# Turning the first x ahead of the key weights, in an attention and feed-forward kernel on eight cores

## The edit

The load of the first x goes ahead of the load of the key weights. Its statistics and power go ahead of the key weights' statistics, its scaling ahead of their scaling, and its turn ahead of their turn. The query weights' statistics and `beta` go behind the key weights' turn. The warm-up has 26 waves for 30; the waves behind `beta` (1) and the turn of the first x (3) become 1 behind that turn and 2 behind the turn of the key weights. The wait for the identity moves to the turn of the first x. In ORDER only the first 22 letters of the first string differ.

```diff
--- before.py
+++ after.py
@@ -78,9 +78,9 @@
 HSLOTS = 3
 MAX_SLOTS = 4
 FIRST_ON_DVE, FIRST_ON_ACT = (0, 1), (2, 3)
-WARM_WAVES = 30
-
-WAVES_AFTER = {("beta",): 1, ("xturn", 0, 1): 3}
+WARM_WAVES = 26
+
+WAVES_AFTER = {("xturn", 0, 1): 1, ("wturn", "wk"): 2}
 
 
 PARTS_OF_KEYS = ["q"] + list(range(NT))
@@ -171,11 +171,11 @@
             return steps + [("band", which, n) for n in range(PARTS)]
         return steps + [("bands", which)]
 
-    loads = [("w_load", "wk"), ("x_load", 0), ("w_load", "wq"), ("xqp_load",), ("x_load", 1), ("w_load", "wv"), ("x_load", 2)]
+    loads = [("x_load", 0), ("w_load", "wk"), ("w_load", "wq"), ("xqp_load",), ("x_load", 1), ("w_load", "wv"), ("x_load", 2)]
     loads += [("rows_load",)] + [("x_load", j) for j in range(3, NT)]
-    keys = [("wstat", "wk"), ("stats", 0), ("rstd", 0), ("wscale", "wk"), ("first_scale",), ("wturn", "wk")] + normal(1)
+    keys = [("stats", 0), ("rstd", 0), ("wstat", "wk"), ("first_scale",), ("wscale", "wk")] + turned(0) + [("wturn", "wk")] + normal(1)
     for j in range(NT):
-        keys += turned(j) + (normal(j + 2) if j + 2 < NT else []) + projected(j)
+        keys += (turned(j) if j else []) + (normal(j + 2) if j + 2 < NT else []) + projected(j)
     queries = [("wstat", "wq"), ("beta",)] + normal("q") + [("wscale", "wq"), ("wturn", "wq")] + turned("q") + projected("q")
 
     values = [("wstat", "wv"), ("wscale", "wv"), ("wturn", "wv")]
@@ -210,7 +210,7 @@
 
 
 ORDER = (
-    "lklllkkqkqkllllqqkqqkkkkklvkkkkkkqqqqqkklvqqqkklkkkkkkvkllkkkmevkkkkkkvmkekkkkkkkkmekkkkkkvkmmekkkmk",
+    "llllkkkkkkkkllqqllqqqqkkklvkkkkkkqqqqqkklvqqqkklkkkkkkvkllkkkmevkkkkkkvmkekkkkkkkkmekkkkkkvkmmekkkmk",
     "kmkmeekkkkkkkmmmkmseksemvvsmmsmppsmvkvmsemvsesvmmmsmvvmvmempspevsevmmmmpsmppsmsmkkspsmmpmspppmsmpsmv",
     "esvpmvmmvvmmvmmpmvvpvmvmmvvmmvvmvffmvmmevvfmmmmmvfvfsmsmmsfmspesmpsmmspmssvmsvpfsmspsmspsmspsmspsmsp",
     "msspmssvmmmesmspmsepsmspsmsvmesvvesmppsmpsmmpssfpmsfmffpmsfmsmfsmfmsspmsmpfmsfmsespfesfmfsmespsmspsm",
@@ -1072,7 +1072,6 @@
                 u = unit_of.get(step)
                 if kind == "wturn":
                     name = step[1]
-                    pe.wait_ge(eye_loaded, 16)
                     pe.wait_ge(w_scaled, NC * (number["wscale", name] + 1))
                     bank = own_bank(step)
                     for c in range(NC):
@@ -1089,7 +1088,9 @@
                     waves(WAVES_AFTER.get(step, 0))
                 elif kind == "xturn":
                     _, which, c = step
-                    if which != 0 and c == 0:
+                    if which == 0 and c == 0:
+                        pe.wait_ge(eye_loaded, 16)
+                    elif c == 0:
                         pe.wait_ge(scaled, number["scale", which] + 1)
                     bank = own_bank(step)
                     if which == "q":
```

## The computation

```python
def _layernorm(x, axis=-1, eps=1e-05):
    ...
    return (x - m) / jnp.sqrt(v + eps)
...
    x = x + _L0_attn_ref(_layernorm(x, axis=-1), wq, wk, wv, wo)          # causal softmax attention
    x = x + _L0_ffn_ref(_layernorm(x, axis=-1), W_r, W_k, W_v, mu_r, mu_k) # sigmoid(r) * (relu(k)**2 @ W_v.T)
```

## Baseline

| | |
|---|---|
| median of 3 runs | 322.17 us (321.0 to 323.82) |
| the profiled execution | 321.6 us; its slowest core spans 319.9 us, the others 318.1 to 319.1 |
| granted TensorE clock | 1.000 on all cores |
| busy, share of the span | TensorE 93%, VectorE 77%, ScalarE 67%, GpSimd 23% |
| chain that ended last | TensorE 61%, VectorE 19%, ScalarE 7%, issue 7%, DMA 3% |

### One profiled run, no edit

The page is one execution under the profiler, slowest core; times in us unless marked ns, Lnnn a source line. Parts: engine busy times, 40 slices in busy tenths (PEclk is TensorE's granted clock), DMA queues, the critical chain, the costliest instruction groups (busy, mean ns, idle before and its releaser), DMA issues.

```text
span 319.9 us, 12210 instructions; the slowest of 8 cores (318.1 to 319.9 us)
## 1 busy us (share of the span) xinstructions
PE 296.8 (93%) x5210; PEld 178.8 (56%) x5210; DVE 246.4 (77%) x527; ACT 214.4 (67%) x309; POOL 72.7 (23%) x190
## 2 busy tenths in 40 slices
PE   8969999999989998999899999899999999989985
PEld 8735545556656565444464445444554466667763
DVE  4796999889999999976789977788876467553342
ACT  1334434467464225699888889887999998888813
POOL 5289978322111000001100021001300221220110
PEclk9999999999999999999999999999999999999999
DMA  6935963411025000000000100000000000001000
GB/s 150 304 121 201 304 222 116 162 48 45 2 69 152 2 0 5 2 2 2 6 3 2 34 3 2 4 2 2 6 2 3 2 4 8 20 4 27 11 18 16
DMA packets 9592, 16.72 MB, mean 52 GB/s; under 512 B 1572, under 2 KB 4628, under 8 KB 9508
## 3 DMA queue, kind: packets, MB, share of 16 engines
q1 hardware_dynamic: 9236, 15.80, 15.5%
q0 software_dynamic: 160, 0.08, 0.1%
q10 hardware_dynamic: 144, 0.07, 0.1%
HBM read 8.20 MB, written 0.53 MB: 27 GB/s over the span
## 4 chain that ended last, share of the span: by engine, by line
PE 61%; DVE 19%; ACT 7%; issue 7%; DMA 3%; POOL 2%; SPq 0%; POOLq 0%; DVEq 0%; ACTq 0%
PE ctx_ps L1221 17%; DVE row_max L929 16%; PE banks L1056 12%; PE banks L1119 9%; PE banks L1158 9%; PE banks L1139 5%; ACT probs L790 4%; PE banks L1269 3%; DMA early<-core_wq 3%; PE banks L1102 1%; PE banks L1288 1%; PE banks L1171 1%; DVE shared L990 1%; POOL shared L677 1%; ACT shared L749 1%
## 5 line engine op out<-in xcount | busy, mean ns | idle before, releaser
L929 DVE TENSOR_REDUCE row_max<-banks 128x1 f32<-128x512 f32 x288 | 179.4, 682 | 32.6 <-PE banks L1158 23.2
L790 ACT ACTIVATE probs<-banks,pow_out 128x1008 f32<-128x1008 f32 (+3 forms) x118 | 115.6, 1026 | 17.5 <-PE banks L1056 15.9
L1056 PE MATMUL banks<-queries,keys 64*64 64x126 f16 (+3 forms) x1856 | 62.4, 238 | 5.2 <-ACT probs L790 1.9
L1158 PE MATMUL banks<-keys,queries 64*64 64x512 f16 (+3 forms) x704 | 58.8, 357 | 5.5 <-DVE row_max L929 2.5
L1221 PE MATMUL ctx_ps<-probs,values 128*32 128x126 f32 (+3 forms) x1304 | 57.7, 308 | 0.5 <-issue 0.5
L1056 PEld LDWEIGHTS banks<-queries,keys 64*64 64x64 f16 x1856 | 34.7, 106 | 37.7 <-ACT probs L790 12.7
L790 ACT ACTIVATE shared<-banks,pow_out 128x1008 f32<-128x1008 f32 (+2 forms) x46 | 47.3, 1063 | 7.1 <-PE banks L1056 7.0
L1221 PEld LDWEIGHTS ctx_ps<-probs,values 128*32 128x32 f32 x1304 | 31.7, 109 | 16.1 <-issue 9.5
L1158 PEld LDWEIGHTS banks<-keys,queries 64*64 64x64 f16 x704 | 19.9, 104 | 31.0 <-DVE row_max L929 13.0
L1139 PE MATMUL banks<-wvT,shared 128*128 128x256 f32 x128 | 34.5, 398 | 0.2 <-DVE row_max L929 0.2
L714 POOL TENSOR_SCALAR_AFFINE_SELECT probs<-probs 62x126 f32<-62x126 f32 x44 | 12.8, 292 | 86.1 <-ACT probs L790 86.1
(11 more groups left out here) (129 smaller groups left out, 261.8 us busy)
## 6 DMA issues: line engine op xcount, KB each, us to landing
keys<-halves SPq DMA_DIRECT2D x24, 256.0 KB, 2.5
values<-core_x SPq DMA_DIRECT2D x8, 512.0 KB, 6.6
shared<-core_xqp SPq DMA_DIRECT2D x1, 640.0 KB, 12.2
queries<-ctx_sb SPq DMA_DIRECT2D x2, 288.0 KB, 2.5
shared<-core_xq SPq DMA_DIRECT2D x4, 126.0 KB
out<-shared SPq DMA_DIRECT2D x4, 126.0 KB
keys<-core_key_rows SPq DMA_DIRECT2D x12, 32.0 KB
queries<-core_query_rows SPq DMA_DIRECT2D x1, 288.0 KB, 13.5
```

The source lines that it names most:

```text
L790: nc.scalar.activation(probs(step[1:])[:, :, 0:w], banks[:, first:first + 2, 0:w], ACT.Exp, scale=pow_out[:, 5:6]).then_inc(probs_ready, 1)
L929: nc.vector.reduce_max(row_max[R, g][:, e, n, c:c + 1], bank, AXX).then_inc(max_done, 1)
L1056: last = nc.tensor.matmul(out[head_rows(half, 64), e, at:at + width_of(R) - first], keys_of(g, h, e, P * kb + 64 * half, 64), by_run(queri ...
L1158: last[e] = nc.tensor.matmul(out[e][head_rows(x, 64), at:at + w], queries_of(g, x, e, slice(RS * r, RS * (r + 1))), keys_of(g, x, e, T * c ...
```

## Expected

The query branch, not TensorE, was taken to bound the kernel where the change acts, its turn staying at 21.01 us. Sum 0 us, perhaps 0.3 us either way from earlier transfers: 322.1 us, range 320.6 to 324.4.

## On the chip

Change in run time: +0.91%.

| | before | after |
|---|---|---|
| median | 321.85 us (321.0 to 323.82, 4 runs) | 325.44 us (324.59 to 326.46, 4 runs) |
| ratio | | 1.0091, 95% interval 1.0046 to 1.0135 |
| spans of the eight cores in the profiled execution | 318.1 to 319.9 us | 319.4 to 323.9 us |
| granted TensorE clock, mean of a core | 1.000 on all | 0.984 to 0.995 |

What follows compares the result with a forecast made beforehand.

Steps and rivals of the forecast that it cites:

- the queries' statistics start when their load lands: Ahead of the queries' turn: their x lands at 14.48 us, VectorE already waiting; load and bytes ahead stay, so no shift.
- 13.4: On VectorE: the query weights' statistics and the factor behind them come about 1 us later, ready near 13.4 us.
- 14.48: Landing time in us of the queries' x, read before the change and claimed to stay, as key weights and first x swap.
- VectorE's 1.45 us of idle time: VectorE's wait before the change for the queries' x, which lands at 14.48 us.
- TensorE does not bound the kernel up to the queries' turn: The query branch bounds up to 21.01 us; from that turn on the chain runs almost wholly through TensorE.
- the first projection starts 2 us earlier: Key branch: the first projection starts near 12.8 us instead of 14.79, followed by the same wait for 21.01.
- 2 us of idle time change place: On TensorE ahead of the queries' turn: the earlier first projection only moves idle time; sum 0 us.
- this way to slower: TensorE has 0.6 us of work up to 21.0, not 2.7; clock falls to 1.2 GHz, adding 3.6 us; one in six.
- The wait of about 2.1 us: TensorE's idle time before the change, from the query weights' turn ending near 18.9 us until the scaled queries are there.
- fewer warm-up matmuls free nothing: Start of the kernel: fewer matmuls of ones free nothing on the path to the first projection.

## Review

### Why the prediction was wrong

The change loads and turns the first x ahead of the key weights. The prediction forecast no change, 322.1 us in a range of 320.6 to 324.4; measured were 325.44 us beside 321.85 us, ratio 1.0091 (1.0046 to 1.0135).

**The main cause.** The change gives TensorE a longer wait, on every core, ahead of the turn of the queries' x, and behind that wait the granted clock falls from 1.00 to 0.50 (1.2 GHz). The matmuls of the next microseconds take up to twice as long, TensorE has no slack there, and the delay is carried to the end. The wait was 0.53 to 2.08 us over the cores before, with no fall anywhere, and is 2.46 to 2.47 us after, with a fall on all eight. Those are the two profiled executions; over all on record, a mean clock of 0.995 or less, which one short fall gives, stands on 3 of 144 cores of the kernel before (18 executions) and on 32 of 32 of the changed one (4 executions). From the queries' turn to the first maximum (the first multiplication of keys with queries, the first step behind what the change touches) it is 14.29 us before and 16.49 us after in the mean over the cores. With 16 matmuls of ones put in the wait, and nothing else touched, that stretch is back at 14.29 us and the kernel takes 322.82 us, ratio 1.0052 where it was 1.0091; in the medians, each against its own runs of the kernel before, the loss shrank from 3.6 to 1.7 us. The other way round, the kernel before with 1.7 us of its matmuls ahead of the wait left out (half of the first key projection) became slower, ratio 1.0057 (1.0039 to 1.0076), and in its profiled execution the one core that kept the clock spans 316.8 us where the others span 318.7 to 321.3. The Trainium skill, "TensorE: Matmul & The Clock Gate", Part 1, says that the lower clock is TensorE's default and that activity is what releases it; the trace agrees, with 0.50 behind the wait and 1.00 a few microseconds of work later.

**The second cause.** The prediction held that the queries' statistics start when their load lands, since that load and the bytes ahead of it stay. It checked that VectorE would be done with the steps moved ahead of them by 13.4 us, against 14.48 on the core it read. The 13.4 was right (13.41 in the mean over the cores); the 14.48 was the latest of the eight. On the other seven these statistics started between 11.74 and 13.21 us before the change. So that step failed. VectorE's 1.45 us of idle time ahead of that load were the slowest core's; before the change two others had 0.47 us there and five had 0.10 us or none, so on those five the statistics already waited for VectorE and not for the load. After the change VectorE comes to these statistics on every core straight from the sum over both weights' statistics, 7.46 us behind the first x's instead of 5.13. The first x starts its way 1.64 us earlier in the mean, but the chain behind it is 2.3 us longer, so that the queries' turn comes 0.68 us later. In the chain stand a wait of 0.65 us for the key weights' power and one of at least 0.54 us for the sum, both of which had other work beside them before, and the key weights' own statistics, which were done before the first x landed and take 1.3 us. With the query weights' statistics put back between the two scalings and a wait filled by 8 matmuls of ones, the kernel takes 321.56 us, ratio 1.0016 (0.9996 to 1.0036), the first x still turned first, and in the mean over the cores its spans are those of the kernel before, 318.00 and 317.99 us. What the change lost is nearly all in these two causes.

**Point by point.**
- That TensorE does not bound the kernel up to the queries' turn, and does so behind it, was right: 2.87 us at the first maximum are 2.9 us in the mean of the spans.
- That the first projection starts 2 us earlier and this is worth nothing was right in kind. It came 1.3 us earlier in the mean (12.89 for 14.22 us), and the time gained turned into waiting.
- "2 us of idle time change place", with a sum of 0 us, was the step that failed and decided the result. Idle time was taken as free because the engine waits in either case. Here the clock of the work that follows fell behind the longer idle time, and came back when it was filled. The prediction named this way to slower, at one chance in six, and priced it at 3.6 us for the full doubling of the stretch behind the queries' turn; it happened on all eight cores and cost 2.2 us in the mean, 1.3 to 2.9 by core.
- It read that chance from the wrong core. The wait of about 2.1 us without a fall, taken as the usual one, is that of the slowest core, the longest of the eight; on the seven others it was 0.53 to 1.10 us. The change did not add a little to a long wait but 1.4 to 1.9 us to the short wait of each of those seven.
- That fewer warm-up matmuls free nothing was right, and they are not the cause of the loss: with the 30 of before the kernel takes 325.07 us, ratio 1.0102. On the core whose first x came last the changed kernel also had a first, earlier fall of the clock, near 11 us, which no core had in the profile with the 30.

Not settled: what makes up the 1.7 us in the medians that the filled wait left. Its profiled execution shows the first maximum only 0.36 us later in the mean, but over its ten executions the eight cores span 319.65 us in the mean, beside 318.24 in the kernel before, and a mean clock of 0.995 or less stands on only 6 of 80 cores. The two profiles understate the difference: that of the kernel before has 318.6 us, above its mean, and that of the filled kernel 319.2, below its own. With so few low clocks, most of the 1.4 us are not the clock's. They were gone with the query weights' statistics put back; how they divide within that chain was not measured. The loads of one execution land up to 2.5 us apart from core to core (the first x's statistics after the change start from 4.69 to 7.21 us), and one profile is one draw of that.

### What to carry to other kernels

Work taken off an engine ahead of a wait that another engine ends gains nothing, and on TensorE it can cost: ask of every forecast "the idle time only moves" how long TensorE then stands still, on each core and not on the slowest alone, and what runs right behind. Where such a wait can't be shortened, matmuls of ones in it are a cheap remedy: here they gave back 2.2 us in the wait itself, and nothing at the start of the kernel. When a step is moved ahead of a load's first reader, add up the moved engine's whole way to that reader, its waits for round trips included, from the rows of a typical core.

### What the runs showed of the hardware

The length of the wait alone does not say whether the clock falls. In the kernel before with half of the first projection left out, cores 0, 1, 2 and 4 fell behind waits of 2.25 to 2.27 us, and core 6 did not behind one of 2.25; the slowest core of the unchanged kernel kept its clock through 2.08 us, while with the query weights' statistics put back one core fell behind 1.12 us and two kept their clock through 1.57 and 1.58. With the wait filled, one core fell at 90 us, where no wait of TensorE in the 5 us before was longer than 0.25 us. No run here tells what else decides it. And eight cores with one program do not get the first bytes alike: the first x's statistics started between 4.69 and 7.21 us in one execution.
